# Two-layer attention and expert network: undivided attention sums kept in DRAM, and a new PE order in the second attention

## The diff under test

In both attentions the saved sum is no longer turned and divided. It goes undivided to DRAM (`sp_keep_o`, 32 stores of 256 KB for each attention, two `o_sb` buffers in turn). The rows of sums are loaded as a small tile of 128x64, VectorE takes its reciprocals a chunk ahead (`dve_rcp`), and they go through DRAM and come back spread over the heads' rows (`o_rcp`); the end stage multiplies `o_raw` by `o_rcp` into `ot`, which has the layout the output projection reads. The PE transposes, the divisions, `o_tm`, `os_` and the ScalarE copy to `ot` go. The first attention has one sum bank for each chunk in place of one with a spare. The raw weights of an end stage are loaded during the attention ahead of it.

In the second attention a `max_pair` ring slot holds two heads (rows 0 to 63 and 64 to 127 of PE) against one half of the keys, in place of one head against both halves; VectorE reduces it to two columns, takes the minimum of the halves, and GpSimd cuts the result in two parts. A step is now twice: one pair, two scores, the value matmuls of 256 of the 512 columns. PE's loop over rounds is written out.

```diff
-            causal_o = overlay.enter_context(nc.psum_tensor("causal_o", [P, CH], F32))
-            spare = overlay.enter_context(nc.psum_tensor("spare", [P, CH], F32))
+            causal_o = [overlay.enter_context(nc.psum_tensor(f"causal_o{h}", [P, CH], F32)) for h in range(CPB)]
...
+        o_sb = [sb(f"o_sb{h}", [P, CH]) for h in range(CPB)]
+        o_raw = sb("o_raw", [P, CH])
+        o_rcp = sb("o_rcp", [P, CH])
+        s_raw = sb("s_raw", [P, SUMS])
+        s_rcp = sb("s_rcp", [P, SUMS])
...
-                    if qc > 0 or not isinstance(i, int) or i > 0:
-                        pe.wait_ge(L.o_saved, CPB * i + qc)
+                    if not isinstance(i, int) or i > 0:
+                        pe.wait_ge(L.o_saved, CPB * (i - 1) + qc + 1)
...
-        def dve_divide(turned, tile, g):
-
-            c = dve_chain[0]
-            t4 = turned.rearrange("p (t j c) -> p t j c", t=TPC, j=HG)
-            dst = o_tm[:, bass.ds(tile, TPC), bass.ds(g * HG * DK, HG * DK)].rearrange("p t (j c) -> p t j c", c=DK)
-            c.link(nc.vector.reciprocal(o_rcp[:, :, :], t4[:, :, :, DK]))
-            c.link(nc.vector.tensor_tensor(dst, t4[:, :, :, 0:DK],
-                                           o_rcp[:, :, :, None].broadcast_to([P, TPC, HG, DK]), ALU.mult))
-
-        def dve_norm(dve, L, job, tile, g):
-
-            dve.wait_ge(L.spare_ready, job + 1)
-            dve_divide(spare[:, :], tile, g)
-            dve.sem_inc(L.spare_free, 1)
-            dve.sem_inc(L.normed, 1)
-
-        def dve_save_o(dve, L, chunk, blocks):
+        def dve_save_o(dve, L, i, qc, blocks):
 
             dve.wait_ge(L.pv_done, blocks)
-            if not isinstance(chunk, int) or chunk > 0:
-                dve.wait_ge(L.spare_ready, chunk)
-            nc.vector.tensor_copy(o_sb[:, :], causal_o[:, :]).then_inc(L.o_saved, 1)
+            if not isinstance(i, int) or i > 0:
+                dve.wait_ge(L.o_kept[qc], 16 * i)
+            nc.vector.tensor_copy(o_sb[qc][:, :], causal_o[qc][:, :]).then_inc(L.o_saved, 1)
...
+        def dve_rcp(dve, st, f):
+
+            dve.wait_ge(st.s_loaded, 16 * (f + 1))
+            if not isinstance(f, int) or f > 0:
+                dve.wait_ge(st.rcp_kept, 16 * f)
+            nc.vector.reciprocal(s_rcp[:, :], s_raw[:, :]).then_inc(st.rcp_done, 1)
...
+        def sp_keep_o(sp, L, i, qc):
+
+            b, g = bg(i)
+            sp.wait_ge(L.o_saved, CPB * i + qc + 1)
+            sp.dma_start(o_scr[L.n][bass.ds(b, 1), bass.ds(g, 1), :, qc * CH:(qc + 1) * CH].rearrange(
+                "b g c n -> (b g c) n"), o_sb[qc][:, :]).then_inc(L.o_kept[qc], 16)
+
+        def heads_of(L, b, hh):
+
+            return o_scr[L.n][bass.ds(b, 1), :, :, hh * CH:(hh + 1) * CH].rearrange("b g (j r) n -> (b g j) r n", j=HG)
+
+        def sp_load_sums(sp, st, L, f, b, hh):
+
+            if not isinstance(f, int) or f > 0:
+                sp.wait_ge(st.rcp_done, f)
+            sp.wait_ge(L.o_kept[hh], 16 * G * (b + 1))
+            sums = heads_of(L, b, hh)[:, DK, :].rearrange("h (x n) -> h x n", n=SUMS)
+            sp.dma_start(s_raw[:, :], sums).then_inc(st.s_loaded, 16)
+
+        def sp_load_o(sp, st, L, f, b, hh):
+
+            sp.wait_ge(st.rcp_done, f + 1)
+            kept = rcp_scr[L.n][hh, :, :]
+            sp.dma_start(kept, s_rcp[:, :]).then_inc(st.rcp_kept, 16)
+            if not isinstance(f, int) or f > 0:
+                sp.wait_ge(st.ot_ready, f)
+            sp.sem_inc(apart_sp, 1)
+            sp.wait_ge(st.rcp_kept, 16 * (f + 1))
+            sp.sem_inc(apart_sp, 1)
+            sp.dma_start(o_raw[:, :], heads_of(L, b, hh)[:, 0:DK, :]).then_inc(st.o_loaded, 16)
+            rows = kept.rearrange("(h x) n -> h (x n)", h=H)
+            sp.dma_start(o_rcp[:, :], rows[:, None, :].broadcast_to([H, DK, CH])).then_inc(st.o_loaded, 16)
...
+        def pair_of(m):
+
+            qt, half, j = m // HG, m // 2 % 2, m % 2
+            return qt, half, (j, j + 2)
+
+        def pe_pair(pe, L, i, p, m, pos, slot):
+
+            if not isinstance(pos, int) or pos > 1:
                 pe.wait_ge(L.ring_free, pos - 1)
-            qt, j = m // HG, PAIR_HEADS[m % HG]
-            r, rows = rows_of(j)
-            ins = nc.tensor.matmul(ring[slot][:, half, :], q_st[p][rows, qt * P:(qt + 1) * P],
-                                   k_st[p][rows, j, half * CH:(half + 1) * CH], start=True, stop=True,
-                                   tile_position=(r, 0))
-            if half == 1:
-                ins.then_inc(L.ring_ready, 1)
-
-        def pe_full_norm(pe, L, chunk, pos, slot):
-
-            pe.wait_ge(L.o_saved, chunk + 1)
-            pe.wait_ge(L.ring_free, pos - 1)
-            for t in range(TPC):
-                last = nc.tensor.transpose(ring[slot][:, 0, t * P:(t + 1) * P], o_sb[:, t * P:(t + 1) * P],
-                                           ident[:, :])
+            qt, half, heads = pair_of(m)
+            for k, j in enumerate(heads):
+                r, rows = rows_of(j)
+                last = nc.tensor.matmul(ring[slot][:, k, :], q_st[p][rows, qt * P:(qt + 1) * P],
+                                        k_st[p][rows, j, half * CH:(half + 1) * CH], start=True, stop=True,
+                                        tile_position=(r, 0))
...
-            s, j = e // HG, e % HG
+            s, j = e // HG, L.HEADS[e % HG]
...
-        def pe_full_values(pe, L, i, p, s):
+        def pe_full_values(pe, L, i, p, s, part):
 
             qc, kt, q0, w, last_step = L.steps[s]
-            pe.wait_ge(L.exp_done, L.E * i + HG * (s + 1))
-            if s == 0:
-                pe.wait_ge(L.v_staged, i + 1)
-            if kt == 0 and (qc > 0 or not isinstance(i, int) or i > 0):
-                pe.wait_ge(L.o_saved, CPB * i + qc)
+            if part == 0:
+                pe.wait_ge(L.exp_done, L.E * i + HG * (s + 1))
+                if s == 0:
+                    pe.wait_ge(L.v_staged, i + 1)
+                if kt == 0 and (qc > 0 or not isinstance(i, int) or i > 0):
+                    pe.wait_ge(L.o_saved, CPB * i + qc)
+            cols = slice(part * CH // 2, (part + 1) * CH // 2)
             for j in range(HG):
-                last = nc.tensor.matmul(full_o[SLOT * j:SLOT * (j + 1), :], v_st[p][:, kt, j, :],
-                                        probs[s % NP][:, j, :], start=(kt == 0), stop=last_step,
+                last = nc.tensor.matmul(full_o[SLOT * j:SLOT * (j + 1), cols], v_st[p][:, kt, j, :],
+                                        probs[s % NP][:, j, cols], start=(kt == 0 and part == 0),
+                                        stop=(last_step and part == 1),
                                         tile_position=(0, SLOT * j))
-            last.then_inc(L.pv_done, 1)
-
-        def pe_full_round(pe, L, i, p, prev, nxt):
+            if part == 1:
+                last.then_inc(L.pv_done, 1)
...
                 pairs = L.pairs_at(s, nxt)
-                for j in range(HG):
+                for part in range(2):
+                    if pairs:
+                        up, m = pairs[part]
+                        if up and m == 0:
+                            pe.wait_ge(L.stacks_loaded[1 - p], 16 * L.loads * ((i + 1) // 2 + 1))
+                        pe_pair(pe, L, i + up, (1 - p) if up else p, m, base + k, L.ring_slot(k))
+                        k += 1
                     if ahead:
-                        pe_score(pe, L, ahead[0], ahead[1], HG * ahead[2] + j)
-                    if pairs:
-                        up, m = pairs[j // 2]
-                        if up and m == 0 and j == 0:
-                            pe.wait_ge(L.stacks_loaded[1 - p], 16 * L.loads * ((i + 1) // 2 + 1))
-                        pe_half_pair(pe, L, i + up, (1 - p) if up else p, m, j % 2, base + k, L.ring_slot(i, k))
-                        k += j % 2
-                pe_full_values(pe, L, i, p, s)
-                if prev and s == L.NORM_PREV:
-                    pe_full_norm(pe, L, CPB * i - 1, base + k, L.ring_slot(i, k))
-                    k += 1
-                if s == L.NORM_0:
-                    pe_full_norm(pe, L, CPB * i, base + k, L.ring_slot(i, k))
-                    k += 1
-            return base + k, L.ring_slot(i, k)
+                        for e in range(2):
+                            pe_score(pe, L, ahead[0], ahead[1], HG * ahead[2] + 2 * part + e)
+                    pe_full_values(pe, L, i, p, s, part)
...
-            with pe.Fori(0, NG // 2 - 1) as u:
-                pe_full_round(pe, L, 2 * u + 1, 1, True, True)
-                pe_full_round(pe, L, 2 * u + 2, 0, True, True)
-            pos, slot = pe_full_round(pe, L, NG - 1, 1, True, False)
-            pe_full_norm(pe, L, CPB * NG - 1, pos, slot)
+            pe_full_round(pe, L, 0, 0, True)
+            for i in range(1, NG):
+                pe_full_round(pe, L, i, i % 2, i < NG - 1)
...
+            nc.vector.tensor_reduce(negmax_h[:, qt // TPC, half, heads[0]:heads[1] + 1:2, qt % TPC],
```

(144 more changed lines are left out.)

198 lines of the change are left out of this document (76 added, 122 removed).

## The computation

```python
x = layernorm(x + attn0(x))     # causal; scores clipped to +-10 before the mask
x = layernorm(x + experts0(x))  # 8 experts of 256, top 2, silu(x W1) * (x W2) @ W3
x = layernorm(x + attn1(x))     # full, with rotary embedding, no mask
x = layernorm(x + experts1(x))  # 4 experts of 512, top 2 by a softmax router, exact gelu
# each attention, per batch and head:
p = exp(scale * q @ k.T)        # 1024 x 1024
o = (p @ v) / p.sum(-1)         # then the heads side by side @ Wout
```

## Baseline

| what | value |
|---|---|
| profiled execution, its time | 1903.04 us |
| its span | 1901.2 us |
| busy share of the span | PE 90%, VectorE (DVE) 76%, ScalarE (ACT) 63%, GpSimd (POOL) 5% |
| 100 to 300 us (first attention) | PE 96%, DVE 87%, ACT 88% |
| 500 to 700 us (first end stage) | PE 97%, DVE 72%, ACT 42% |
| 1000 to 1500 us (second attention) | PE 96%, DVE 90%, ACT 77%, PE's granted clock 1.00 |
| 1700 to 1800 us (second end stage) | PE 80%, DVE 69%, ACT 57% |
| DMA | 69.07 MB, mean 36 GB/s |

### One profiled run, no edit

How to read it: one execution, slowest core, us unless ns; L and a number is a source line. 1 busy time by engine, 2 the same in 40 slices (tenths; PEclk the granted TensorE clock), 3 DMA queues, 4 the chain that set the end, 5 groups by cost and what they waited for, 6 DMA issues and landing times.

```text
span 1901.2 us, 31713 instructions
## 1 busy us (share of the span) xinstructions
PE 1705.9 (90%) x9440; PEld 866.5 (46%) x9440; DVE 1451.9 (76%) x2661; ACT 1201.6 (63%) x1858; POOL 94.3 (5%) x123
## 2 busy tenths in 40 slices
PE   6899999799999999759999999999999986888887
PEld 3333433356565666423333333333333324656665
DVE  2788888757777777567898888889889825777776
ACT  3788888643444444206777777777777775665565
POOL 1000000001101110110000000000000000000010
PEclk9899999899999999958999999999999997998999
DMA  7431212101110011120010000000000001000000
GB/s 223 128 106 50 61 49 61 67 1 34 34 34 17 18 33 33 34 74 2 27 39 21 21 22 21 21 21 21 21 22 21 21 1 45 7 7 6 6 11 12
DMA packets 44967, 69.07 MB, mean 36 GB/s; under 512 B 16080, under 2 KB 25168, under 8 KB 44256
## 3 DMA queue, kind: packets, MB, share of 16 engines
q1 hardware_dynamic: 44896, 68.28, 12.2%
HBM read 42.03 MB, written 26.21 MB: 36 GB/s over the span
## 4 chain that ended last, share of the span: by engine, by line
PE 69%; DVE 13%; ACT 9%; issue 7%; DVEq 1%; DMA 1%; POOL 0%; SPq 0%; ACTq 0%; POOLq 0%
PE full_o L696 13%; PE score L683 12%; PE hid_pair L971 12%; ACT probs L745 6%; PE causal_o L458 5%; PE bank L1067 5%; PE triple L442 4%; PE max_pair L659 3%; DVE cprobs L521 2%; PE bank L980 2%; PE bank L1079 2%; PE bank L1003 2%; PE bank L897 1%; DVE negmax L783 1%; PE hid_pair L903 1%
## 5 line engine op out<-in xcount | busy, mean ns | idle before, releaser
L783 DVE TENSOR_REDUCE negmax<-max_pair 128x1 f32<-128x1024 f32 x512 | 599.6, 1217 | 71.1 <-PE max_pair L659 64.1
L745 ACT ACTIVATE probs<-score 128x512 f32<-128x512 f32 x1024 | 528.9, 604 | 151.3 <-PE score L683 151.3
L659 PE MATMUL max_pair<-k_st,q_st 64*128 64x512 f32 x1024 | 406.2, 475 | 23.4 <-DMA q_st<-q_scr 19.3
L683 PE MATMUL score<-q_st,k_st 64*128 64x512 f32 x1024 | 383.8, 452 | 33.2 <-ACT probs L745 23.9
L683 PEld LDWEIGHTS score<-q_st,k_st 64*128 64x128 f32 x1024 | 171.1, 186 | 304.4 <-ACT probs L745 283.0
L491 ACT ACTIVATE cprobs<-triple 128x1536 f32<-128x1536 f32 x192 | 268.4, 1456 | 38.7 <-PE triple L442 38.5
L696 PE MATMUL full_o<-probs,v_st 128*32 128x512 f32 x2048 | 273.2, 606 | 0.0
L659 PEld LDWEIGHTS max_pair<-k_st,q_st 64*128 64x128 f32 x1024 | 172.1, 191 | 81.4 <-DVE negmax L783 39.6
L971 PE MATMUL hid_pair<-x_hi,w_hi 128*128 128x512 f32 x384 | 181.0, 471 | 7.5 <-ACT act_s L1181 7.5
L1176 ACT ACTIVATE act_s<-hid_pair 128x512 f32<-128x512 f32 x128 | 76.4, 597 | 154.7 <-PE hid_pair L971 154.7
L521 DVE TENSOR_SCALAR cprobs<-cprobs 128x1536 f32<-128x1536 f32 (+6 forms) x272 | 162.8, 622 | 0.4 <-ACT cprobs L491 0.4
(11 more groups left out here) (144 smaller groups left out, 1752.5 us busy)
## 6 DMA issues: line engine op xcount, KB each, us to landing
k_st<-k_scr SPq DMA_DIRECT2D x64, 128.0 KB, 2.9
q_st<-q_scr SPq DMA_DIRECT2D x128, 64.0 KB, 2.4
q_st<-q_scr SPq DMA_DIRECT2D x16, 512.0 KB
k_st<-k_scr SPq DMA_DIRECT2D x64, 104.0 KB
q_scr<-qk_hi SPq DMA_DIRECT2D x24, 256.0 KB, 2.9
k_scr<-qk_hi SPq DMA_DIRECT2D x24, 256.0 KB, 3.1
q_scr<-qk_lo SPq DMA_DIRECT2D x16, 256.0 KB, 2.9
k_scr<-qk_lo SPq DMA_DIRECT2D x16, 256.0 KB, 3.2
```

The costliest lines, as they stand in the source:

```text
L659: ins = nc.tensor.matmul(ring[slot][:, half, :], q_st[p][rows, qt * P:(qt + 1) * P], k_st[p][rows, j, half * CH:(half + 1) * CH], start=Tr ...
L683: nc.tensor.matmul(sbank[L.score_bank(e)][:, :], k_st[p][rows, j, kt * P:(kt + 1) * P], q_st[p][rows, q0:q0 + w], start=True, stop=True, t ...
L745: nc.scalar.activation(probs[s % NP][:, j, :], sbank[L.score_bank(e)][:, :], ACT.Exp, scale=SCALE).then_inc(L.exp_done, 1)
L783: nc.vector.tensor_reduce(negmax[:, qt // TPC, j, qt % TPC:qt % TPC + 1], ring[slot][:, :, :].rearrange("p a n -> p (a n)"), AXX, ALU.max, ...
```

## Expected

The prediction took a chain of scores, exponentials and value blocks to bound the second attention, with no engine full, and PE to be fullest in the first. Savings of 50 + 18 + 12 = 80 us gave 1828 us, range 1785 to 1875.

## Timing with the edit

Change in run time: -4.6%.

The kernel takes 1818.14 us (median of 4 runs, 1815.96 to 1820.77) against 1904.85 us before, a ratio of 0.9541 (95% interval 0.9504 to 0.9577): 87 us less. The forecast was 1828 us. The profiled execution took 1815.96 us, with a span of 1814.1.

A forecast was written before the change was run, and what follows sets the result against it.

The forecast's parts named there:

- 35 and 15 us for the second attention: Second attention: 35 us from removing turned and divided sums, 15 us from a shorter step over 256 steps; 50 us less.
- 18 for the first: First attention, PE fullest: each round loses 1.8 us of turns and waiting, counted as 1.1; 18 us over 16 rounds.
- 12 for the end stages: End stages: about 8 us from turns removed and perhaps 4 from two handovers shortened by weights already loaded.
- the new order of PE: Second attention: splitting the values feeds ScalarE mid-step, so a step falls 0.06 to 2.55 us; 15 us over 256 steps.
- the new traffic costs nothing: Whole kernel: the extra DRAM traffic runs beside queues that are mostly idle; no time was counted for it.
- the turned sums: Second attention: two turned and divided sums cost about 2.3 us of a 44.1 us round; removing them 16 times saves 35 us.
- the floor: Second attention: with the values split, VectorE's 2.35 us for two reductions becomes the least time of a step.
- The chain that the forecast described: Second attention: a score's bank frees after its exponential, the last score waits, and the 1.06 us value block delays the next.
- The strongest way to be slower: Second attention: four PE switches and shorter matmuls make steps 2.85 us, 61 us more; near 1925 us. Slower by over 0.5%: 0.06.
- GpSimd's cut hold up the maxima: Second attention, part of the slower case: VectorE and GpSimd hand the maxima over late by 2 us a round.
- a turn less in each of 16 chunks: End stages: a turn of the same size as in the attentions goes from each of 16 chunks, about 8 us in all.
- The handovers: Into the end stages: weights already loaded shorten two handovers by perhaps 4 us.

## Afterwards

### Why the prediction was right, and where its terms were off

The forecast was 1828 us with a range of 1785 to 1875; 1818.1 us came. The direction and the size hold, but the size is in part luck: the terms were 35 and 15 us for the second attention, 18 for the first and 12 for the end stages, and the traces show 30.7, 10.8, 21.6 and 21.3, with 2.7 us more ahead of the first attention. Two steps behind these terms were wrong: what the new order of PE is worth, and that the new traffic costs nothing. A third, the written-out rounds, was left out.

The main cause of the gain is that the attention sums are no longer turned and divided between the steps. With the value matmuls whole, the old weave of scores and pairs and PE's loop all put back, the kernel still took 1832.4 us, ratio 0.961 to before; about 74 of the 87 us are there. That kernel keeps the undivided sums and what comes with them (the pairs of two heads, the cut of the maxima on GpSimd, the weights loaded ahead), and these parts were not tried apart from each other. But the traces say where the time goes. In the second attention that kernel took 667.4 us from first to last value matmul against 698.1, 30.7 us less, with the step at 2.61 us in both. Before, the value blocks around a turned sum stand further apart than others:

```profile
1203.13 1.06 PE L696 MATMUL full_o<-probs,v_st 128*32 128x512 f32 x8
1204.12 0.66 PE L670 MATMUL max_pair<-ident,o_sb 128*128 128x128 f32 x4
...
1206.71 1.06 PE L696 MATMUL full_o<-probs,v_st 128*32 128x512 f32 x8
```

They are 3.58 us apart in this chunk and 3.31 in the round's other one (1225.17 to 1228.48), and 2.61 elsewhere; over 32 chunks this is about 27 of the 30.7 us. The forecast had 35, a round of 44.1 us less 16 steps, all of it put down to the turned sums; a part of that is the copy of the sum, which stays.

The term that failed was the new order of PE in the second attention, with the value matmuls of a step in two halves of 256 columns. It was sized as 0.06 us a step, 15 us in all, from a step of 2.55 us. The step became 2.46 us, which would be 38 us, and yet the stretch gained only 10.8 us more. The missing 27 us are at the ends of the chunks: a chunk takes 41.44 / 2 = 20.72 us and not 8 x 2.46 = 19.68. Of these 1.04 us, 0.60 are the wait of the next chunk's value matmuls for ScalarE's copy of the sum, 1.83 us where a half step has 1.23, and 0.44 are one score that waits for an exponential more than the others, as the rotation of the three score banks skips one at the border of two chunks. Both are in the kernel before too, and the forecast counted neither. With whole values and a step of 2.61 us both are nearly hidden. VectorE, whose 2.35 us for two reductions the forecast took as the floor, was not what set the step, though it was close: its reductions started 1.23 us apart, each behind its pair, where two without a wait took 2.36 us. PE set it: it ran through the half step without a pause, and with both heads of a pair taken from the same rows the half step grew by 0.23 us. That kernel took 1937.4 us; 78 us of its loss are in its longer chunks, and 38 in the first two, where the granted clock stayed at 0.50.

The chain that the forecast described was right. With whole values and the old weave the chain of waits read score 0.44, exponential 0.61, score 0.49, values 1.00, and the step was 2.61 us again.

The written-out rounds of PE got no term, and that was the step left out. They bring nothing by themselves: with whole values the kernel took 1834.3 us written out and 1832.4 us in the loop. But the value halves need them. With the halves inside the loop it took 1843.7 us, since each of the six jumps back stalled PE by 2.7 to 3.0 us, with the granted clock at 0.50 to 0.57 in the 4 us behind each; and the kernel before with the halves alone took 1927.5 us, slower than before at all. So the halves are worth about 11 us written out and cost about 15 us of the second attention in a loop (682.8 against 667.4 us). The Trainium skill, in "Runtime: NRT & Kernel Launch", section "Instruction fetch mechanics", says that a taken branch whose target has left the window of fetched instructions forces a fetch by DMA before execution can go on. The trace agrees: a turn of the loop with the halves, whose body has 768 matmuls, brought 9 packets of instructions and a stall, and the same loop with whole values, 512 matmuls, brought none and had no stall.

The strongest way to be slower had a step of 2.85 us from the four switches of PE, between row pairs and value columns. It did not come: a half step of 1.23 us has both its switches in it. Nor did GpSimd's cut hold up the maxima: its two operations took 0.20 and 0.22 us. The 1925 us given for this way don't add up either: from 1907.8, 61 and 32 us more and 65 less (35, 18 and 12) make 1936.

In the first attention the forecast was 18 us and the trace shows 21.6, by two things that the forecast had wrong and that partly cancel. PE lost its turns and its wait, ScalarE became the limit at 17.27 us a round with 0.53 us of waiting, and a round fell from 19.05 (238.54 to 257.59, VectorE's copies) by 1.8 us, all of what PE lost, where the forecast held ScalarE nearer its limit; over 16 rounds that would be 28 us. But the forecast also let the extra DRAM traffic run beside queues that are mostly idle, at no cost. Between 110 and 120 us, where the weights are now loaded, the DMA engines were full; VectorE waited 3.30 us for the store of a saved sum, ScalarE 3.37 us for scores just behind it, and one round took 21.1 us (99.31 to 120.42). That the loads caused the waits is read from their place in time; no run moved them. The second sum bank is a small part: with one bank the stage took 4.2 us more, and 0.31 us a round.

For the end stages, 12 us were forecast, 8 of them for a turn less in each of 16 chunks, and the traces show 5.7 and 15.6. In the first end stage the eight chunks gained only 1.8 us together. In the second they gained 13.5: from the first to the last of VectorE's eight multiplies it is 251.4 us (1495.06 to 1746.44), where the eight copies before stood 264.9 apart. That VectorE's copy, PE's turn and ScalarE's copy to `ot` were all on the way there, and not the turn alone, is likely but wasn't tried by itself. The second end stage also varies: it took 320.3 to 322.1 us in four traces of the kernel after and its variants, and 326.1 and 328.5 in two whose edits lie elsewhere. The handovers gave 1.8 us each: the first multiply comes 1.1 and 1.2 us behind the last value matmul, and the copy came 2.8 and 3.0 behind it.

The comparison with both heads from the same rows bears on a rule of the Trainium skill, in "TensorE: Matmul & The Clock Gate", section "Part 3: Packing small matmuls — row/col tiling": a weight load overlaps matmuls in flight only where the row group differs. The trace does not agree: with both heads from the same rows, the second head's weights were loaded at 1200.49 us, for 0.19 us, inside the first head's matmul on these rows (1200.38, 0.50 us). What came later was the second matmul itself, by 0.35 us, where pairs from both halves of the rows start together.

### What to carry to other kernels

Where no engine is full, follow the chain from one buffer's release to the next, and split the block that stands in it; but look also at the copies and waits that the old order hid, for they take back what the split gave (here 27 of 38 us). Weigh a longer unrolled loop body by the instruction packets and by the "issue" waits at its back edge: an order that is good written out can lose in a loop. Small fixed work between steps on the busiest engine (turns, divisions) can be worth more than its own duration: around a turn of 0.66 us in the second attention the value blocks stood 0.97 us further apart in one chunk of a round and 0.70 in the other. And look at new traffic where it is densest, not at its mean: 53 GB/s over the whole kernel were 396 GB/s in the 10 us in which a store came late.

### What was not expected of the hardware

- The same PE loop stalled or not with the length of its body: no wait over 1.0 us with 512 matmuls in it, and with 768 or a few more a stall at each of six jumps back, of 2.7 to 3.0 us in one kernel and 4.0 to 4.8 in another.
- A stall of 2.74 us was followed by about 4 us at a granted clock of 0.52 to 0.62, so its cost is more than the wait; all six stalls of that kernel were, and cost 4.4 us each.
- Eight value matmuls of 256 columns take 0.57 us in the chain and eight of 512 take 0.99: 0.15 us of each block does not shrink with the columns.
- A kernel can stay at the lower clock with PE busy throughout: with both heads of a pair from the same rows the granted clock was 0.50 from 840 to 900 us at a PE busy share of 100%, and rose at about 918; the kernel after had 0.98 between 840 and 860. In both kernels PE had been nearly idle from 780 to 800 us, with the clock at 0.50. Why the clock stayed low is open.
